# Routing a feed-forward pass's first group, and normalising a stage's first batch, in the stage ahead of it

### Which function is being tuned?

```python
x = L0_attn_x
x = x + 0.5 * _L0_ffn_ref(_layernorm(x), gate_w, gate_bias, w1, w2, w3, ws1, ws2, ws3)     # ffn0a
x = x + _L0_attn_ref(_layernorm(x), w_in, b_in, w_out, b_out)                              # att
x = x + 0.5 * _L0_ffn_ref(_layernorm(x), ...)                                              # ffn0b
x = x + 0.5 * _L1_ffn_ref(_layernorm(x), router_w, w_gate, w_up, w_down)                   # ffn1a
x = x + _L1_attn_ref(_layernorm(x), ...)          # gau: ln, gated attention in spans of 64, ln
x = x + 0.5 * _L1_ffn_ref(_layernorm(x), ...)                                              # ffn1b

def _L0_ffn_ref(x, ...):                       # 16 experts of width 64, and one shared
    scores = sigmoid(x @ gate_w.T)
    s = scores + gate_bias                     # the best 2 of 4 groups of experts,
    ...                                        # and of those the best 4 experts: comb
    h = silu(einsum('td,eid->tei', x, w1)) * einsum('td,eid->tei', x, w3)
    y = einsum('tei,edi,te->td', h, w2, comb)
    z = silu(x @ ws1.T) * (x @ ws3.T) @ ws2.T
    return y + z

def _L1_ffn_ref(x, ...):                       # 8 experts of width 256
    top_w, top_i = top_k(softmax(x @ router_w.T), 2)
    combine = ...                              # top_w over its sum, at top_i
    h = silu(einsum('nd,ehd->neh', x, w_gate)) * einsum('nd,ehd->neh', x, w_up)
    return einsum('ned,ne->nd', einsum('neh,edh->ned', h, w_down), combine)
```

### What does the change do?

The routing is moved out of `phase_moe` into a function `routing` whose tiles and semaphores outlive a stage, and every stage gets a list of steps of the next one that it issues among its own. ffn0b's and ffn1b's first group are routed inside the attention stages, ffn1a's inside ffn0b, ffn0a's inside the setup; ffn0a and ffn1a carry the moments and the normalised tiles of batch 0 of the attention stage behind them. A feed-forward stage begins with its first group's weights already on the way to DRAM. The work itself, its operations and its shapes, is the same. Some tiles (`xh`, `xl`) are now shared with the first attention stage.

```diff
...
+            sp.dma_start(raw_rt[:], a["ffn0_router"]).then_inc(small_in, 16)
             for n in range(3):
                 sp.dma_start(raw[:, n, :], a["ffn0_w"][:, n, :]).then_inc(w_in[n], 16)
...
+            lead.sync(sp)["rows"](lead.g0)
...
             act.wait_ge(small_in, 32)
-            act.activation(k.rth[:], raw_rt[:], ACT.Copy).then_inc(high_done, 1)
+            act.activation(w.rth[:], raw_rt[:], ACT.Copy).then_inc(high_done, 1)
+            high(0)
+            first["norm"](lead.g0)
+            first["norm2"](lead.g0)
+            high(1)
+            first["xh"](lead.g0)
+            high(2)
+            first["lout"](lead.g0)
+            first["tanh"](lead.g0)
+            first["norm"](lead.g0 + 1)
+            first["norm2"](lead.g0 + 1)
             act.wait_ge(att_in, 16 * 4)
             act.activation(t.w_h[:], raw_att[:], ACT.Copy).then_inc(high_done, 1)
-            act.wait_ge(k.x_in, 16)
-            act.wait_ge(consts_in, 16)
+            first["cturn"](lead.g0)
+            first["xh"](lead.g0 + 1)
...
+        @block.tensor
+        def _(pe):
+            first = lead.tensor(pe, consts_in)
+            first["turn"](lead.g0)
+            first["logit"](lead.g0)
+            first["lturn"](lead.g0)
+            first["cturn"](lead.g0)
+            first["turn"](lead.g0 + 1)
...
+            invert = lead.gpsimd(pool)["rstd"]
             pool.wait_ge(zeroed, 2)
+            invert(lead.g0)
+            invert(lead.g0 + 1)
...
+            dve.wait_ge(k.x_in, 16)
+            first["stats"](lead.g0)
+            first["aggr"](lead.g0)
+            dve.wait_ge(high_done, 1)
+            dve.tensor_tensor(w.rtl[:], raw_rt[:], w.rth[:].bitcast(F32), ALU.subtract).then_inc(lead.router_in, 1)
+            low(0)
+            first["stats"](lead.g0 + 1)
+            low(1)
+            first["xl"](lead.g0)
+            first["aggr"](lead.g0 + 1)
+            low(2)
+            for name in ("r1", "r2", "r3", "r4", "r5"):
+                first[name](lead.g0)
             dve.wait_ge(high_done, 5)
             dve.tensor_tensor(t.w_l[:], raw_att[:], t.w_h[:].bitcast(F32), ALU.subtract)
+            first["xl"](lead.g0 + 1)
...
+def routing(nc, k, layer, turn_no, prior=None):
...
+    def tensor(pe, free, count=16):
+        def turn(g):
+            pe.wait_ge(norm_done, g + 1)
+            if g > r.g0:
+                pe.wait_ge(comb_t, g)
+            else:
+                pe.wait_ge(free, count)
+            for t in range(TG):
+                mm = pe.transpose(misc[:, t * P:(t + 1) * P], xn[:, t, :], k.ident)
+            mm.then_inc(xt_turned, 1)
+
+        def logit(g):
+            q = g % 2
+            pe.wait_ge(xl_done, g + 1)
+            if g == r.g0 and r.router_count > 0:
+                pe.wait_ge(r.router_in, r.router_count)
+            pe.matmul(misc, r.w.rth[:], xh_sb[:, q, :], start=True, stop=False)
+            pe.matmul(misc, r.w.rth[:], xl_sb[:, q, :], start=False, stop=False)
+            pe.matmul(misc, r.w.rtl[:], xh_sb[:, q, :], start=False, stop=True).then_inc(logits_t, 1)
+
+        def lturn(g):
+            pe.wait_ge(logits_out, g + 1)
+            for t in range(TG):
+                mm = pe.transpose(misc[:, t * P:(t + 1) * P], logits[:, t * P:(t + 1) * P], k.ident)
+            mm.then_inc(logits_turned, 1)
+
+        def cturn(g):
+            pe.wait_ge(route, (g + 1) * ROUTE)
+            if g > r.g0:
+                at_least(pe, y_added, g - 1)
+            elif r.prior is not None:
+                pe.wait_ge(r.prior.y_added, r.prior.end - 1)
+            for t in range(TG):
+                mm = pe.transpose(misc[0:NE, t * P:(t + 1) * P], comb[:, t, :], k.ident)
+            mm.then_inc(comb_turned, 1)
+
+        return dict(turn=turn, logit=logit, lturn=lturn, cturn=cturn)
...
+    def routed(h, c, steps):
+
+        for name, f in steps.items():
             g = h + (2 if name in early else 1)
-            if slot[name] == c and g0 <= g < end:
+            if slot[name] == c and g0 + (2 if name in early else 1) <= g < end:
                 f(g)
+
+    def follows(h, c, steps):
+
+        if follow is not None:
+            for back, at, name, n in follow.beside_pass:
+                if (h, c) == (end - back, at) and name in steps:
+                    steps[name](n)
...
         def _(sp):
+            write = r.sync(sp)["rows"]
             if ahead is not None:
                 ahead.load_plain(sp)
...
-                sp.wait_ge(comb_t, g + 1)
-                sp.dma_start(k.rows[g % 2, 0:NE, :], combt[:, g % 2, :]).then_inc(rows_out[g % 2], 16)
+                if g > g0:
+                    write(g)
                 sp.wait_ge(rows_out[g % 2], 16 * (g // 2 + 1))
...
-            for h in range(g0 - 2, end):
+            for h in range(g0, end):
                 for c in range(NC):
-                    if h >= g0:
-                        up_and_gate(h, c)
-                        if c >= LAG:
-                            project(h, c - LAG)
-                        elif h > g0:
-                            project(h - 1, NC - LAG + c)
-                        if slot["yturn"] == c and h > g0:
-                            yturn(h - 1)
-                    chain(h, c, (("turn", turn), ("logit", logit), ("lturn", lturn), ("cturn", cturn)))
+                    up_and_gate(h, c)
+                    if c >= LAG:
+                        project(h, c - LAG)
+                    elif h > g0:
+                        project(h - 1, NC - LAG + c)
+                    if slot["yturn"] == c and h > g0:
+                        yturn(h - 1)
+                    routed(h, c, steps)
+                    follows(h, c, later)
...
+class FirstBatch:
+
+
+    routes = False
+
+    def __init__(self, nc, k, sb, sem, beside_pass, unit, shift):
+        NB = S // P
+        self.k, self.NB, self.beside_pass, self.unit, self.shift = k, NB, beside_pass, unit, shift
+        self.st, self.mv, self.veps, self.rstd = (sb("st", [P, NB, 6]), sb("mv", [P, NB, 2]), sb("veps", [P, NB]),
+                                                  sb("rstd", [P, NB]))
+        self.xn = sb("xn", [P, NB, D])
+        self.moments, self.eps_done, self.rstd_done, self.norm_done = (sem(s) for s in
+            ("moments", "eps_done", "rstd_done", "norm_done"))
+
+    def sync(self, sp):
+        return {}
+
+    def tensor(self, pe, free, count):
+        return {}
+
+    def scalar(self, act):
+        return {}
+
+    def vector(self, dve):
+        def stats(n):
+            for t in range(4 * n, 4 * n + 4):
+                ins = dve.bn_stats(self.st[:, t, :], self.k.x[:, t * P:(t + 1) * P])
+            if 4 * n + 4 == self.NB:
+                ins.then_inc(self.moments, 1)
+
+        def aggr(n):
+            dve.wait_ge(self.moments, 1)
+            pause(dve, self.k)
+            for t in range(self.NB):
+                ins = dve.bn_aggr(self.mv[:, t, :], self.st[:, t, :])
+            ins.then_inc(self.moments, 1)
+            dve.wait_ge(self.moments, 2)
+            dve.tensor_scalar(self.veps[:], self.mv[:, :, 1], self.unit, self.shift, ALU.mult, ALU.add)\
+               .then_inc(self.eps_done, 1)
+
+        return dict(stats=stats, aggr=aggr)
+
+    def gpsimd(self, pool):
+        def rstd(n):
+            pool.wait_ge(self.eps_done, 1)
+            pool.tensor_tensor(self.rstd[:], self.veps[:], self.k.neghalf[:, 0:self.NB], ALU.pow).then_inc(self.rstd_done, 1)
+
+        def norm(n):
+            if n == 0:
+                pool.wait_ge(self.rstd_done, 1)
+            for t in range(2 * n, 2 * n + 2):
+                ins = pool.tensor_scalar(self.xn[:, t, :], self.k.x[:, t * P:(t + 1) * P], self.mv[:, t, 0:1],
+                                         self.rstd[:, t:t + 1], ALU.subtract, ALU.mult)
+            if 2 * n + 2 == self.NB:
+                ins.then_inc(self.norm_done, 1)
+
+        return dict(rstd=rstd, norm=norm)
...
+        tail = SECTIONS - 1
+        for t, name, g in lead.beside_attention:
+            put(tail + t, "lead", name, g)
...
+        for t, name, g in lead.beside_gated:
+            put(B - 1 + t, "lead", name, g)
...
+        beside = [(1, 0, "stats", 0), (1, 1, "stats", 1), (1, 2, "aggr", 0), (1, 3, "rstd", 0)]
+        begun = batch_ahead("att", early, beside + [(1, 4 + n, "norm", n) for n in range(4)], 1.0, EPS)
+        phase_moe(nc, k, "ffn0a", ffn0a, begun)
...
+        ffn0b.beside_attention = [
+            (0.30, "stats", g), (0.35, "aggr", g), (0.36, "rstd", g), (0.45, "norm", g), (0.50, "norm2", g),
+            (0.60, "stats", g + 1), (0.65, "aggr", g + 1), (1.25, "turn", g), (1.26, "xh", g), (1.27, "xl", g),
+            (1.30, "rstd", g + 1), (1.31, "norm", g + 1), (1.32, "norm2", g + 1), (1.34, "logit", g), (1.341, "lout", g),
+            (1.42, "lturn", g), (1.421, "tanh", g), (1.58, "r1", g), (1.59, "r2", g), (1.60, "r3", g), (1.61, "r4", g),
```

(110 more changed lines are left out.)

458 lines of the change are left out of this document (255 added, 203 removed).

### What did one profiled run look like?

How to read it: one execution, slowest core, us unless ns; L and a number is a source line. 1 busy time by engine, 2 the same in 40 slices (tenths; PEclk the granted TensorE clock), 3 DMA queues, 4 the chain that set the end, 5 groups by cost and what they waited for, 6 DMA issues and landing times. The chain is left out here.

```text
span 1858.1 us, 25902 instructions
## 1 busy us (share of the span) xinstructions
PE 1649.1 (89%) x8360; PEld 1150.9 (62%) x8360; DVE 1287.8 (69%) x3879; ACT 1018.6 (55%) x1718; POOL 774.1 (42%) x725
## 2 busy tenths in 40 slices
PE   3999779898999899996999969999996976999998
PEld 2777545555555455543677747777775865777776
DVE  4787567787778777862777647767765865767765
ACT  3666315565565566564666535555554643565554
POOL 3555511311321211112466636655554613655555
PEclk9999859999999999998999989999998997999999
DMA  4222111111111111100333331211110001211121
GB/s 135 93 95 92 54 31 34 19 19 24 24 28 20 24 19 33 19 11 1 111 115 115 98 89 48 91 47 46 48 45 1 1 1 46 92 58 52 58 71 38
DMA packets 58230, 95.01 MB, mean 51 GB/s; under 512 B 9312, under 2 KB 17120, under 8 KB 58096
## 3 DMA queue, kind: packets, MB, share of 16 engines
q1 hardware_dynamic: 55984, 91.07, 17.2%
q10 hardware_dynamic: 2112, 2.30, 0.4%
HBM read 76.76 MB, written 2.88 MB: 43 GB/s over the span
## 5 line engine op out<-in xcount | busy, mean ns | idle before, releaser
L923 ACT ACTIVATE att_probs<-banks 128x1024 f32<-128x1024 f32 (+3 forms) x384 | 306.1, 811 | 193.4 <-PE banks L834 191.3
L410 ACT ACTIVATE banks<-banks 128x512 f32<-128x512 f32 x384 | 223.8, 583 | 266.6 <-PE banks L323 262.2
L1048 DVE CUSTOM_DVE_ANT_0 banks<-banks,att_mask 128x128 f32<-128x128 f32 (+3 forms) x512 | 234.4, 525 | 68.5 <-PE banks L815 68.0
L815 PE MATMUL banks<-arena 128*128 128x512 f32 (+3 forms) x768 | 249.2, 406 | 27.4 <-DMA arena<-att_parts 15.1
L963 POOL TENSOR_SCALAR_AFFINE_SELECT att_probs<-att_probs 128x512 f32<-128x512 f32 x128 | 81.2, 635 | 419.1 <-ACT att_probs L923 419.1
L815 PEld LDWEIGHTS banks<-arena 128*128 128x128 f32 x768 | 133.1, 198 | 148.8 <-issue 89.7
L447 POOL TENSOR_TENSOR ffn1b_hid_l<-ffn1b_hid,ffn1b_hid_h 128x512 fp32r<-128x512 f32 x128 | 165.3, 1291 | 126.5 <-ACT ffn1b_hid_h L415 126.5
L447 POOL TENSOR_TENSOR ffn1a_hid_l<-ffn1a_hid,ffn1a_hid_h 128x512 fp32r<-128x512 f32 x128 | 165.8, 1295 | 123.6 <-ACT ffn1a_hid_h L415 123.6
L834 PE MATMUL banks<-arena 128*128 128x512 f32 (+3 forms) x768 | 205.0, 352 | 0.5 <-ACT att_probs L923 0.4
L1050 DVE TENSOR_REDUCE att_mx<-banks 128x1 f32<-128x512 f32 x256 | 162.3, 685 | 32.8 <-PE banks L815 32.6
L853 PE MATMUL banks<-att_probs,att_v_aug 128*32 128x512 f32 (+3 forms) x1536 | 165.5, 503 | 0.6 <-POOL att_probs L963 0.5
(11 more groups left out here) (385 smaller groups left out, 3744.5 us busy)
## 6 DMA issues: line engine op xcount, KB each, us to landing
ffn0a_share<-weight_rows SPq DMA_DIRECT2D x128, 128.0 KB, 3.0
ffn0b_share<-weight_rows SPq DMA_DIRECT2D x128, 128.0 KB, 3.0
ffn1a_share<-weight_rows SPq DMA_DIRECT2D x64, 256.0 KB, 4.3
ffn1b_share<-weight_rows SPq DMA_DIRECT2D x64, 256.0 KB, 4.2
arena<-att_parts SPq DMA_DIRECT2D x16, 384.0 KB
arena<-att_parts SPq DMA_DIRECT2D x128, 48.0 KB
w_raw<-in_ffn_w_dram SPq DMA_DIRECT2D x12, 256.0 KB, 2.9
out_dram<-x SPq DMA_DIRECT2D x8, 256.0 KB, 2.3
```

The lines of the kernel that those rows point to most:

```text
L410: act.activation(gate if c < NSCALED else sil[:], gate, ACT.Silu).then_inc(silu_done, 1)
L815: mm = pe.matmul(bank[:, at:at + width], q_st[:, n % 3, t * P:(t + 1) * P], k_pad[:, n % 2, j, c * G:c * G + width], start=True, stop=True ...
L923: act.activation(probs[:, unit % NPROB, 2 * pair:2 * pair + 2, 0:c], score_ps[:, pair, :, 0:c], ACT.Exp, scale=SCALE).then_inc(exped, 1)
L1048: ins = dve.tensor_tensor_reduce(now, now, mask[:, G - width:G], 1.0, -3e38, ALU.add, ALU.max, best)
```

### What were the times without the change?

| | us |
|---|---|
| median of 3 runs | 1869.71 (1866.71 to 1872.05) |
| the profiled execution | 1860.86 |
| its span | 1858.1 |
| TensorE busy in the span | 1649.1 (89%) |
| VectorE busy | 1287.8 (69%) |
| ScalarE busy | 1018.6 (55%) |
| GpSimd busy | 774.1 (42%) |

### Did it help?

The edit saved 2.8% of the run time.

The changed kernel took 1813.65 us (median of 4 runs, 1810.27 to 1823.11) against 1868.21 us of the kernel before (4 runs, 1864.58 to 1872.05). The ratio is 0.9716, with a 95% interval from 0.9673 to 0.9759. The profiled execution took 1810.27 us; its span is 1808.5 us, 49.6 us less than the 1858.1 us of before. TensorE's mean granted clock went from 0.960 to 0.973.

The account below looks back on a forecast made before the run. TensorE fills the stages but idles at six starts: 85.1 - 9 - 7 - 5 - 7.5 - 4 - 4 = 48.6 us, with some 6 returned 55 saved, so 1869.7 becomes about 1815 us, between 1798 and 1834.

Parts of the forecast that it names:

- six starts: At the stage starts TensorE stands almost idle under one serial chain: 17.66, 10.63, 17.67, 13.79, 11.51 and 13.81 us, 85.1 together.
- What the setup keeps: In the setup the chain still awaits input, identity and attention weights and outlasts the setup: 9 of 17.7 us stay.
- What the attention stage keeps: In the attention stage VectorE's routing steps stand behind its last residual steps: some 7 of 17.7 us stay exposed.
- What ffn1a loses: At ffn1a's start SyncE's plain loads, once hidden under the chain, stand ahead of the expert weights' load: about 5 us lost.
- What the full stages pay: In the running stages: 7.5 us for TensorE's moved work, 4 for GpSimd's normalised tiles, 4 for queue waits.
- TensorE's moved work: Moved work takes TensorE time where it is full: about 2.5 us at full clock in each of three stages, 7.5 in all.
- GpSimd's: The normalised tiles on GpSimd, 7.86 us each, delay the low halves by 2 us each, 4 in all.
- waits in the queues: Waits in the in-order queues: a further 4 us, a guess that no profile row sizes.
- What comes back: The clock, no longer falling for long, and the earlier load of the weights return some 6 us.

### Why was the prediction right, and which of its terms were not?

**The main cause, and its size.** The prediction said that at each of the six starts TensorE stands idle under one serial chain, 85 us in all, and that moving the chains into the stage ahead pays for most of them. The two traces show it: TensorE waited at the starts, and these became 65.5 us shorter (six differences, from 36.07 to 30.10, 10.96 to 0.33, 18.08 to 8.39, 14.16 to 0.32, 11.83 to 0.32 and 14.17 to 0.31 us), the stages between them 15.9 us longer, and the span 49.6 us shorter. Parts of the change taken back alone cost what they had saved: with ffn1b's first group routed at its own start the kernel took 1830.95 us, 17.3 more than the changed 1813.65; with the first batches of the attention stages normalised at their own starts it took 1837.48 us, 23.8 more. The forecast of 1815 us stood 1.4 us from the measured 1813.65; that it stood so near is luck, as the terms below show.

**Not mainly the clock.** The lower clock around the borders goes along with the idle time, and the mean granted clock did rise from 0.960 to 0.973. When TensorE was fed with extra matmuls during three of the six starts of the kernel before, the main matmuls behind them ran at full clock (0.48 us each in place of 0.77), and the kernel took 1861.42 us against 1866.2: some 5 us, not 55. The chain waits for VectorE, ScalarE and loads, and the steps of the first two took as long at either level (at ffn0b's start VectorE's 7.22 us at 0.50 and 7.25 at 0.88). "TensorE: Matmul & The Clock Gate" of the Trainium skill, Part 1, says that the clock follows how busy the array has recently been; the trace agrees, with 0.50 granted from 856.59 to 864.98 us, when TensorE had done nothing since 851.62.

**What the setup keeps: put at 9 us, it was 11.7.** The prediction's reason was that the chain needs the input, the identity and the attention weights to land. The trace of the changed kernel shows other things at the chain's head: the input is there and VectorE takes the moments at 6.08 us, but GpSimd sets memory until 10.88 and only then takes the inverse root, and ScalarE's first step waits until 11.54 for the gate bias, the last of two small loads.

```profile
7.34 3.57 DVE L373 TENSOR_SCALAR nmean<-mv 128x4 f32<-128x4 f32 x1
7.42 3.50 DVE L374 TENSOR_SCALAR veps<-mv 128x4 f32<-128x4 f32 x1
8.57 2.31 POOL L169 MEMSET att_v_aug<- 128x2672 f32 x1
...
11.08 1.01 POOL L345 TENSOR_TENSOR rstd<-veps,neghalf 128x4 f32<-128x4 f32 x1 [0.19 <-DVE veps L374]
11.54 0.31 ACT L139 ACTIVATE rth<-setup_raw_rt 128x128 fp32r<-128x128 f32 x1 [6.80 <-DMA gate_bias<-in_L_ffn_gate_bias_dram]
...
12.81 0.86 ACT L307 ACTIVATE xn<-x,nshift,rstd 128x128 f32<-128x128 f32 x2
```

GpSimd's part of the moments is done at 12.37 and ScalarE's first normalising step starts at 12.81, so an earlier gate bias alone would give about 0.4 us here, an estimate from these rows; no run moved it. From that step to ffn0a's first main matmul it is 17.29 us, where the kernel before took 14.63 (21.44 to 36.07). Some 2.1 us of the difference come from the second group: its transpose begins 2.88 us ahead of the first main matmul (27.22 to 30.10), as its copies now belong to the setup, and began 0.74 us ahead before. 17.66 us of chain less the 5.97 us saved is 11.7 kept.

**What the attention stage keeps: put at 7 us, it was 10.7.** The prediction saw that the choice of experts stands behind the last residual steps on VectorE. It counted 7 of 17.67 us as exposed; from the last copy of attention's output to ffn0b's first main matmul the time fell only from 27.7 to 20.7 us, so 10.7 stay. Behind the choice (855.28 to 860.30) the transposes, copies and the store still follow, 4.6 us up to the first main matmul, which the prediction's reason leaves out. The carried transposes and router matmuls also lie between attention's own last steps on TensorE. With the choice put ahead of the residual steps the wait behind the last residual sum fell from 8.39 to 0.35 us and that stretch was 17.7 us; the kernel took 1812.45 us, which can't be told from 1813.65.

**What ffn1a loses: put at 5 us, it was 10.5.** The prediction took the 5 us in which SyncE issues the plain loads. It left out that the weights then also take longer to arrive: their load was issued at 1061.30 and they were first used at 1069.27, 8.0 us later, where ffn1b's take 3.2 us (issued at 1503.13, used at 1506.30). The likely cause is that the plain loads' bytes compete with theirs: from 1064 to 1068 us the DMA engines were busy 98% of the time, at 389 GB/s. With the weights' load put first and the plain loads behind it, the first product came 3.3 us after the first main matmul instead of 13.1, ffn1a took 305.7 us instead of 316.5, and the kernel 1803.1 us instead of 1813.65. This is the largest single loss in a running stage, and the change does not need it.

**What the full stages pay: put at 15.5 us, it was about 7.7.** The prediction had 7.5 us for TensorE's moved work, 4 for GpSimd's and 4 for waits in the queues. The traces show 2.2 us in ffn0a, 3.1 in the first attention stage (574.5 us against 571.4 from its first exponential to its last), 1.6 in ffn0b and 0.8 in the gated stage; ffn1a shows nothing once its loads are in order (305.7 us against 305.4). The 3.1 us of the attention stage are less than the same work there differs from one execution to the next (572.2 to 581.7 us in the kernels that carry these steps), so this sum may well be some microseconds off. That a good part of the steps fell into gaps that the stages' last group or batch had anyway is the likely reason; no run shows it step by step.

**What comes back: put at 6 us, it was about 5.5.** In the first attention stage the stretch from its first matmul to its first exponential fell from 48.5 to 46.1 us as the clock had not yet fallen, and ffn1b became 3.1 us shorter, as its weights are on their way to DRAM before it begins: its first product with them lags the first main matmul by 3.1 us instead of 5.65.

So the mechanism was right, and the sum came out right because errors of its terms cancelled and the rest fell the right way. With the sizes of the traces it is 85.1 - 11.7 - 10.7 - 10.9 - 7.7 + 5.5 = 49.6 us, as the two spans differ (10.9 for ffn1a by its trace, 316.5 less 305.7). The prediction took 12.3 us too little off at the setup, the attention stage and ffn1a, 7.8 too much in the full stages, and gave back 0.5 too much: 5.0 us between its 54.6 and the 49.6 of the traces. The medians differ by 54.6 us (1868.21 and 1813.65), 5 more than the spans of the two profiled executions, and no runs here tell that from chance. That the measured time met the forecast to 1.4 us is luck; that it fell inside the range of 1798 to 1834 is not, as the 12.3 us alone would have made it some 1827.

### What carries over to other kernels?

In this kernel a stage's opening chain through several engines cost its whole latency, 10.6 to 17.7 us, at every border, and carrying it into the stage ahead took four of six borders down to 0.3 us. The stages ahead gave some of that back, and the span kept 49.6 of the 65.5 us. Then look at what the chain used to hide: here ten plain loads on one queue became the new wait, and putting the load that is needed first at the head of the queue was worth a further 10 us (1803.1 us against 1813.65). Where a carried step stands in an in-order queue decides how much of the chain stays exposed: the choice of experts behind attention's last residual steps left 8.4 us at that border.

### What did the runs show of the hardware?

A tiny VectorE operation can last until a GpSimd one ends. In the setup of the changed kernel two TENSOR_SCALAR operations on 4 elements a partition took 3.57 and 3.50 us (about 0.17 us elsewhere) and both end at 10.9 us, where GpSimd's memset from 8.57 ends (10.88). In the four other traces of kernels with this setup the first of the two starts anywhere from 6.91 to 7.83 us, takes 4.01 to 3.09, and always ends at 10.92. In the kernel before, a much larger VectorE subtraction under the memsets was not held: it took 1.36 us, as did the next two.

```profile
6.04 1.36 DVE L157 TENSOR_TENSOR wgl<-setup_raw,wgh 128x1152 fp32r<-128x1152 f32 x1 [1.45 <-ACT wgh L132]
```

"SBUF — State Buffer" of the Trainium skill, in "SBUF: two separate sides", says that VectorE and GpSimd share a pair of ports that one of them holds for a whole instruction. By that page a VectorE operation takes them in a two-port mode, or with two inputs, then only against a GpSimd operation that reads; a memset reads nothing, so the unheld subtraction agrees. The held rows end with the memset, as a held port would have it; in which mode they ran no row shows. GpSimd's inverse root stands behind the same memset in its program, and ScalarE was waiting for the gate bias until 11.54, so the hold can have cost the end little.

Identical work differed in time from one execution to the next. From attention's first exponential to its last the changed kernel took 574.5 us; with the weights' load first it took 572.2, with ffn1b's first group routed at its own start 572.2, with the choice of experts moved 577.7, and with the first batches normalised at their own stages 581.7, with a mean granted clock of 0.99, 0.99, 0.99, 0.98 and 0.97. The same stretch of the kernel before took 571.4 us at 0.99, and 581.4 at 0.97 in the variant with extra matmuls at other stages' starts. None of these edits changes TensorE's work in this stretch, some 3310 matmuls in each. A change worth 3 us in this stage can be read in its place in the trace, but not in a few runs' times.
